# Input layout and queues, zeros for TensorE, and new hand-written orders in an attention and FFN kernel on 8 cores

## The chip, the cores and the metric

The kernel runs on the 8 cores of one Trainium2 chip, one launch, no traffic between the cores. The metric is the device time in microseconds of the slowest core. A change counts as measurable from about 2% on.

## What is computed

The input x is (2, 1024, 256) in float32. Each row is layer-normalized; from the result come a latent-attention branch and a quantized linear branch, and both are added to x.

```
xn = (x - mean) / sqrt(var + 1e-5)
q  = xn @ Wq                         # 16 heads of 16
k, v = (xn @ Wkv_down) @ Wk_up, (xn @ Wkv_down) @ Wv_up
q, k: 4 plain dims, 12 rotated by position (cos, sin)
attn = softmax(q k^T / 4, causal) v
ffn  = qdq(xn) @ qdq(Wffn)^T         # fp8 quantize and dequantize, by blocks of 128
out  = x + attn + ffn
```

## The kernel before

**Split of the work.** Core c takes batch c // 4 and 4 of the 16 heads (64 output columns). So every core loads the whole x of its batch (1 MB) and normalizes it whole: 8 tiles of 128 rows, worked on as 4 chunks of 2 tiles.

**Stages.** For a chunk c: `stats`/`aggr` (L523, L527, VectorE) take mean and variance of a tile, `root` (L446, ScalarE) the square root for the chunk, `recip`, `square`, `cube`, `rstd` (L531 to L545, VectorE) refine its inverse, `xn` (L550, VectorE) normalizes a tile. `xt` transposes the chunk on TensorE (L680) and copies it out of PSUM (ScalarE L453). `fold` (L668, copied by ScalarE at L441) multiplies the two k/v weights once; it waits for the DMA wkdv. `A` (L691) projects the chunk with the folded weights; it waits for wq, fold and xt. `prod` (L565 to L568, VectorE) multiplies by the rotation table, `sum` (L304) joins the sines, `rest` and `last` (L308, L313) split the float32 words into three bf16 parts, `dup` (L463, ScalarE) copies; `turn` (L708) transposes q or k of the chunk, copied out at L467 (ScalarE) or L584 (VectorE).

**Attention.** `s.i.u` (L725, L734) is one bank of scores of query tile i, of which VectorE takes the row maximum (`block_max`, L592), 36 in all. The scores use PSUM banks 0 to 2 in turn, so TensorE waits for the maximum of three units before. `max` and `low` (L600, L607, VectorE) turn the maxima of a stage into the two bf16 words of a shift, and `shift` (TensorE L745, ScalarE L482) puts them beside the queries. `t` (L756) computes the scores again, transposed and shifted, and ScalarE takes the exponential (L494), 36 in all; GpSimd's `mask` (L379) zeroes the diagonal; `pv` (L778) multiplies by v. `oev` (L503), `ot` (L787), `inv` (L614), `ot` (L620) end a stage. The five stages are tiles 0-1, 2-3, 4-5, 6 and 7.

**FFN.** For each chunk and for the weight ("w"): `amax` (L631), `scale` (L636), `qinv` (L641) on VectorE, `vq` (L387, GpSimd), `abs` (L475, ScalarE), `raise` (L320, `raise_magnitude`), `add` (L395), `round` (L410) on GpSimd, then `xdt` (L804, L509), `ffn` (L817, L652), `fadd` (L426, L428), and `out` (L326) adds everything.

**What sets the order.** Four strings, one for each engine (L100 to L129), list the steps in order of issue; every engine works its own list strictly in order, and semaphores between steps are counted from the lists. PSUM banks for T and the misc bank are assigned by the order of TensorE's list. A few kinds of step (`raise`, `rest`, `last`, `sum`, `turn`, `xt`, `out`) can stand in the list of either of two engines.

**Loads.** SP's queue issues five loads of x (tile 0, tile 1, then tiles 2-3, 4-5, 6-7; `X_LOADS`, L57), the FFN weight (L336) and a block of ones (L337). ScalarE's queue issues wkdv, wq and the table (L433 to L435). In DRAM x lies as 128 rows of 8 tiles, so a tile's 1 KB pieces stand 8 KB apart. TensorE starts with 7 multiplications of zeros (`warm.7`, L664).

Of the kernel before, what the change touches and what calls it, by code (L numbers as in the profile page):

```python
# [97 lines left out]

PE_STEPS = """  # L100
    warm.7 fold xt.0 A.0 xt.1 xt.2 A.1 A.2 turn.0.1 turn.0.0 xt.3 s.1.1 s.0.0 A.3 turn.1.0 turn.1.1 s.1.0 wt s.2.2
    s.3.3 turn.2.0 s.3.1 s.2.0 turn.2.1 s.3.0 s.2.1 s.3.2 shift.0 turn.3.0 s.5.4 t.0.0.2 t.0.0.0 s.4.4 s.5.1 s.5.5
    xdt.0 t.0.1.0 turn.3.1 shift.1 s.4.0 s.5.0 pv.0.0 s.5.2 t.1.0.0 t.1.0.2 pv.0.1 t.1.1.0 s.4.2 s.5.3 s.4.1 t.1.3.2
    ffn.0 s.4.3 t.1.2.2 t.1.3.0 s.6.3 t.1.2.0 pv.1.0 s.6.0 pv.1.1 s.6.6 pv.1.2 shift.2 pv.1.3 s.7.7 t.2.0.0 t.2.3.2
    t.2.2.0 s.6.5 s.6.4 t.2.0.2 s.6.2 ot.0 t.2.4.0 s.7.0 s.7.6 t.2.5.2 t.2.1.0 s.6.1 t.2.5.0 pv.2.0 t.2.3.0 t.2.2.2
    s.7.5 t.2.4.2 s.7.4 pv.2.1 xdt.1 pv.2.2 s.7.2 shift.3 pv.2.3 s.7.3 t.3.4.0 t.3.0.0 t.3.2.0 ot.1 pv.2.4 s.7.1
    pv.2.5 ffn.1 t.3.1.0 pv.3.0 t.3.5.0 shift.4 t.3.3.0 pv.3.1 t.3.6.0 pv.3.2 t.4.1.0 xdt.2 t.4.2.0 pv.3.3 t.4.0.0
    pv.3.4 t.4.3.0 pv.3.5 t.4.5.0 pv.3.6 ffn.2 t.4.7.0 t.4.6.0 pv.4.0 ot.3 pv.4.1 t.4.4.0 pv.4.2 xdt.3 pv.4.3 pv.4.4
    ffn.3 pv.4.5 pv.4.6 ot.2 pv.4.7 ot.4"""
ACT_STEPS = """  # L110
    fold root.0 root.1 root.2 xt.0 root.3 exp xt.1 val.0 xt.2 dup.0 abs.w val.1 abs.0 val.2 turn.0.1 dup.1 dup.2 xt.3
    turn.1.0 turn.1.1 val.3 dup.3 turn.2.0 turn.2.1 shift.0 t.0.0.2 t.0.0.0 xdt.0 t.0.1.0 turn.3.1 shift.1 t.1.0.0
    oev.0 t.1.1.0 t.1.0.2 t.1.3.2 t.1.2.2 t.1.3.0 t.1.2.0 abs.1 abs.2 shift.2 oev.1 t.2.0.0 t.2.3.2 t.2.0.2 t.2.2.0
    t.2.4.0 t.2.5.2 t.2.1.0 t.2.5.0 t.2.3.0 t.2.2.2 t.2.4.2 xdt.1 abs.3 shift.3 t.3.0.0 t.3.2.0 t.3.4.0 oev.2 t.3.1.0
    t.3.5.0 shift.4 t.3.3.0 t.3.6.0 t.4.1.0 t.4.2.0 t.4.0.0 xdt.2 t.4.3.0 oev.3 t.4.5.0 t.4.6.0 t.4.7.0 t.4.4.0 xdt.3
    oev.4"""
# [758 lines left out]
```

## Time and profile before

| | us |
|---|---|
| three runs: lowest, median, highest | 73.08, 73.58, 102.61 |
| the profiled execution, its own time | 73.41 |
| its span (first to last instruction, slowest core 7) | 71.6 |
| outside the span (73.41 - 71.6) | 1.8 |
| spans of the eight cores | 70.2 to 71.6 |
| busy: PE, DVE, POOL, ACT | 56.9, 48.9, 39.4, 39.7 |

A span counts from a core's first to its last instruction. PE is TensorE, DVE VectorE, ACT ScalarE, POOL GpSimd, SP the engine that only issues DMAs. Times inside are from the start of the span of core 7.

### The profile page before, as it was taken

What the parts mean: (1) busy time and instruction counts of PE and PEld (TensorE: products, weight loads), DVE (VectorE), ACT (ScalarE), POOL (GpSimd) and SP (SyncE); (2) the same over time, 40 slices, a digit from 0 to 9 for tenths busy, and PEclk for the clock granted to TensorE, in tenths of its full rate; (3) what the DMA queues carried; (4) which work ended last, traced back from release to release, by engine and by line L of the source; (5) the groups of instructions that cost most, each with busy time, mean ns of one, the idle gap of its engine ahead of it and who ended that gap; (6) DMA issues with size and microseconds to landing.
All of it is one profiled execution on the core that took longest, in us unless ns stands there. A gap on an engine that the chain in (4) does not pass through costs nothing.

```text
span 71.6 us, 1947 instructions; the slowest of 8 cores (70.2 to 71.6 us)
## 1 busy us (share of the span) xinstructions
PE 56.9 (79%) x729; PEld 35.2 (49%) x729; DVE 48.9 (68%) x142; ACT 39.7 (55%) x82; POOL 39.4 (55%) x59
## 2 busy tenths in 40 slices
PE   3991001599998699998999998999999969999920
PEld 1350001399895486645544733555525536564600
DVE  2030369974999997999999999599986840023260
...
DMA packets 2425, 1.84 MB, mean 26 GB/s; under 512 B 1512, under 2 KB 2024, under 8 KB 2408
## 3 DMA queue, kind: packets, MB, share of 16 engines
...
q8 instruction: 6, 0.10, 0.6%
q14 instruction: 3, 0.02, 0.1%
HBM read 1.46 MB, written 0.26 MB: 24 GB/s over the span
## 4 chain that ended last, share of the span: by engine, by line
DVE 42%; PE 39%; DMA 11%; issue 1%; ACT 1%; SPq 1%
DVE block_max L592 25%; DMA xs<-x 11%; PE ps L778 9%; PE ps L691 9%; PE ps L756 6%; PE ps L680 5%; DVE shift L607 5%; PE ps L734 2%; DVE stats L523 2%; PE ps L817 2%; DVE xn L550 2%; PE ps L787 2%; PE ps L708 1%; PE ps L725 1%; SPq L334 1%
## 5 line engine op out<-in xcount | busy, mean ns | idle before, releaser
L592 DVE TENSOR_REDUCE block_max<-ps 128x1 f32<-128x512 f32 (+2 forms) x36 | 22.8, 681 | 1.9 <-PE ps L734 1.9
L494 ACT ACTIVATE probs<-ps 128x512 f32<-128x512 f32 x36 | 19.9, 599 | 3.8 <-PE ps L756 2.6
L778 PE MATMUL ps<-probs,v_sb 128*17 128x128 f32 (+1 forms) x216 | 12.9, 313 | 0.0
L734 PE MATMUL ps<-qk 96*128 96x512 bf16 (+2 forms) x56 | 12.7, 304 | 0.2 <-DVE block_max L592 0.2
L756 PE MATMUL ps<-qk 104*128 104x128 bf16 (+1 forms) x108 | 12.3, 238 | 0.0
L680 PE MATMUL ps<-ident,xn 128*128 128x128 f32 x16 | 3.7, 391 | 7.7 <-DVE xn L550 7.7
L756 PEld LDWEIGHTS ps<-qk 104*128 104x128 bf16 x108 | 7.4, 97 | 4.0 <-issue 2.4
L379 POOL TENSOR_SCALAR_AFFINE_SELECT probs<-probs 128x512 f32<-128x512 f32 x8 | 5.0, 634 | 6.0 <-ACT probs L494 6.0
L691 PE MATMUL ps<-wfold,xt_sb 128*128 128x192 f32 x32 | 7.7, 402 | 0.8 <-ACT xt_sb L453 0.8
L523 DVE BATCH_NORM_STATS2 stats<-xs 128x6 f32<-128x256 f32 x8 | 3.3, 416 | 7.0 <-DMA xs<-x 7.0
L387 POOL TENSOR_TENSOR scaled<-w_sb,qinv 64x256 f32<-64x256 f32 x1 | 0.6, 606 | 13.2 <-DVE qinv L641 13.2
L691 PEld LDWEIGHTS ps<-wfold,xt_sb 128*128 128x128 f32 x32 | 6.7, 240 | 1.4 <-issue 1.1
L320 POOL TENSOR_SCALAR raised<-raised 128x512 f32<-128x512 f32 (+1 forms) x5 | 6.8, 1363 | 0.8 <-ACT raised L475 0.8
L680 PEld LDWEIGHTS ps<-ident,xn 128*128 128x128 f32 x16 | 2.9, 204 | 8.3 <-DVE xn L550 8.2
L734 PEld LDWEIGHTS ps<-qk 96*128 96x128 bf16 x56 | 5.0, 97 | 3.7 <-DVE block_max L592 1.7
L652 DVE TENSOR_TENSOR ffn_sb<-ps,unit_scale 128x256 f32<-128x256 f32 x4 | 1.7, 421 | 7.2 <-PE ps L817 7.1
L395 POOL TENSOR_TENSOR summed<-scaled,raised 128x512 f32<-128x512 f32 (+1 forms) x5 | 5.8, 1161 | 0.0
L467 ACT COPY qk<-ps 96x512 f32<-96x512 f32 x6 | 3.4, 584 | 4.0 <-PE ps L708 4.0
L387 POOL TENSOR_TENSOR scaled<-xn,qinv 128x512 f32<-128x512 f32 x4 | 4.1, 1037 | 2.5 <-DVE qinv L641 2.5
L778 PEld LDWEIGHTS ps<-probs,v_sb 128*17 128x17 f32 x216 | 3.8, 95 | 3.5 <-issue 1.2
L410 POOL TENSOR_TENSOR quantized<-summed,raised 128x512 bf16<-128x512 f32 x4 | 5.1, 1269 | 0.0
L725 PE MATMUL ps<-late_keys,ident_bf 128*128 128x128 bf16 (+2 forms) x16 | 4.5, 278 | 0.3
...
## 6 DMA issues: line engine op xcount, KB each, us to landing
...
out<-out_sb SPq DMA_DIRECT2D x3, 64.0 KB, 1.7
...
wkdv_sb<-wkdv ACTq DMA_DIRECT2D x1, 96.0 KB, 3.4
wfold<-wq ACTq DMA_DIRECT2D x1, 64.0 KB, 7.5
w_sb<-wffn SPq DMA_DIRECT2D x1, 64.0 KB, 8.2
qk<-ones SPq DMA_DIRECT2D x1, 64.0 KB
```

The source lines that it names most:

```text
L320: tensor_scalar(big, big, LEAST_RAISED, None, ALU.max).then_inc(raised_ready[c], 1)
L379: nc.gpsimd.affine_select(out=own, in_=own, compare_op=ALU.is_ge, fill=0.0, base=0, pattern=[[0, HG], [1, P]], channel_multiplier=-1).then ...
L395: nc.gpsimd.tensor_tensor(work_of(summed, c), work_of(scaled, c), work_of(raised, c), ALU.add)\
L410: nc.gpsimd.tensor_tensor(work_of(quantized, c), work_of(summed, c), work_of(raised, c), ALU.subtract).then_inc(rounded, 1)
L494: tbank_inc(nc.scalar.activation(probs[:, k % PR, h:h + heads, 0:n * P], ps[:, tbank(e), :].rearrange("p (h n) -> p h n", h=heads), ACT.Ex ...
L592: nc.vector.tensor_reduce(block_max[:, i, h:h + heads, max_slot(unit)], ps[:, b, :].rearrange("p (h n) -> p h n", h=heads), axis=AX.X, op= ...
L680: ins = nc.tensor.transpose(ps[:, tbank(e), (a * CT + t) * P:(a * CT + t + 1) * P], xn[:, c * CT + t, a * P:(a + 1) * P], ident[:, :])
L691: ins = nc.tensor.matmul(projection(c)[:, t, :], xt_sb[:, c, a, t * P:(t + 1) * P], wfold[:, a, :], start=(a == 0), stop=(a == EH - 1))
L725: nc.tensor.matmul(to, ident_bf[:, :], late_keys[:, :].unsqueeze(1).to_broadcast([P, heads, P]), start=True, stop=False, skip_group_check= ...
L734: ins = nc.tensor.matmul(to, qk[0:SPLIT_ROWS, 0, i // CT, h0 + k, q0:q0 + P], keys, start=not has_diagonal, stop=True, skip_group_check=True)
L756: ins = nc.tensor.matmul(ps[:, tbank(e), k * n * P:(k + 1) * n * P], qk[:, 1, j // CT, h0 + k, j % CT * P:(j % CT + 1) * P], qk[:, 0, i // ...
L778: ins = nc.tensor.matmul(ps[32 * h:32 * h + VC, O_BANK, at:at + n * P], v_sb[:, j, h, :], probs[:, k % PR, h, 0:n * P], start=(q == 0), st ...
```

## The change

- In DRAM, x is laid out by chunks: the 128 rows of a pair of tiles stand together, 2 KB a row. The five loads of x are the same pieces as before. On SP's queue nothing follows them until the last has landed; then the ones.
- ScalarE's queue issues wq, wkdv, the table and now also the FFN weight, in that order.
- TensorE multiplies zeros more often: 9 at the start, 6 behind `fold`, 8 that first wait for tile 1 of x and stand ahead of `xt.0`, and twice 2 behind `xt.0`: 27 instead of 7.
- All four orders are new. On VectorE the whole chain of chunk 0 (`recip.0` to `xn.1`, `amax.0`) now stands ahead of `stats.2`; before, `stats.2` stood ahead of `recip.0`. On ScalarE `xt.0` stands ahead of `root.1`. On GpSimd `vq.0` and `raise.0` stand ahead of `rest.0` and `last.0`.
- Steps change engines: VectorE takes `xt.2` (from ScalarE), `raise.1`, `raise.2`, `raise.3`, `last.1` and `sum.0`, `out.0`, `out.2` (from GpSimd) and gives up `sum.1`, `sum.3`, `rest.0`, `rest.2`, `out.3` (to GpSimd). `turn.2.1` is its copy instead of `turn.0.0`'s.
- Behind the last `shift` TensorE has 9 `t`, 12 `pv`, 3 `ffn`, 2 `xdt`, 3 `ot`; before it had 10, 14, 2, 2, 3.

```
 PE_STEPS = """
-    warm.7 fold xt.0 A.0 xt.1 xt.2 A.1 A.2 turn.0.1 turn.0.0 xt.3 s.1.1 s.0.0 A.3 turn.1.0 ...
+    warm.9 fold warm.6 warm.8.1 xt.0 warm.2 warm.2 A.0 xt.1 xt.2 A.1 turn.0.0 turn.0.1 A.2 s.1.1 s.1.0 s.0.0 xt.3
+    turn.1.0 turn.1.1 A.3 s.2.2 s.2.0 shift.0 s.3.3 s.3.2 t.0.0.2 t.0.0.0 t.0.1.0 s.3.0 s.3.1 turn.2.0 s.2.1 turn.2.1
...
+    pv.2.4 ot.1 pv.2.5 s.7.3 t.3.1.0 t.3.2.0 pv.3.0 xdt.2 pv.3.1 t.3.5.0 pv.3.2 shift.4 pv.3.3 t.3.6.0 t.4.0.0 ffn.2
+    pv.3.4 t.4.1.0 t.4.4.0 t.4.2.0 ot.2 pv.3.5 t.4.6.0 pv.3.6 xdt.1 t.4.3.0 pv.4.0 t.4.7.0 ffn.1 pv.4.1 pv.4.2 xdt.3
+    pv.4.3 t.4.5.0 ffn.3 pv.4.4 pv.4.5 ot.3 pv.4.6 pv.4.7 ot.4"""
 ACT_STEPS = """
-    fold root.0 root.1 root.2 xt.0 root.3 exp xt.1 val.0 xt.2 dup.0 abs.w val.1 abs.0 val.2 turn.0.1 dup.1 dup.2 xt.3
+    fold root.0 xt.0 root.1 abs.0 root.2 val.0 root.3 exp xt.1 dup.0 abs.w turn.0.0 turn.0.1 dup.1 val.1 val.2 xt.3
...
 DVE_STEPS = """
-    set stats.0 aggr.0 stats.1 aggr.1 stats.2 recip.0 stats.3 square.0 aggr.2 cube.0 stats.4 rstd.0 aggr.3 xn.0
-    stats.5 recip.1 xn.1 square.1 aggr.4 cube.1 aggr.5 stats.6 rstd.1 recip.2 stats.7 square.2 aggr.6 cube.2 xn.2
...
+    set stats.0 aggr.0 stats.1 aggr.1 recip.0 square.0 cube.0 rstd.0 xn.0 xn.1 amax.0 stats.2 scale.0 aggr.2 stats.3
+    qinv.0 aggr.3 stats.4 aggr.4 recip.1 stats.5 square.1 aggr.5 cube.1 stats.6 rstd.1 prod.0 aggr.6 recip.2 stats.7
+    amax.w aggr.7 square.2 xn.2 cube.2 sum.0 xn.3 recip.3 rstd.2 square.3 xn.4 scale.w cube.3 xn.5 rstd.3 qinv.w
+    amax.1 xn.6 xt.2 amax.2 xn.7 prod.1 amax.3 scale.3 scale.2 scale.1 qinv.2 qinv.1 qinv.3 prod.2 last.1 s.1.1 s.1.0
+    s.0.0 max.0 low.0 sum.2 prod.3 s.2.2 s.2.0 s.3.3 s.3.2 s.3.0 s.3.1 s.2.1 turn.2.1 max.1 raise.1 low.1 s.5.2 s.4.0
+    s.5.1 s.5.4 s.4.1 s.4.2 s.5.0 s.5.5 s.4.4 s.4.3 s.5.3 raise.3 max.2 turn.3.0 inv.0 ot.0 low.2 raise.2 wt s.6.2
+    s.6.5 s.6.0 s.6.6 s.6.3 s.6.4 ffn.0 s.7.6 s.6.1 s.7.1 max.3 s.7.0 s.7.2 low.3 s.7.4 s.7.7 out.0 s.7.5 inv.1 ot.1
+    s.7.3 max.4 low.4 ffn.2 inv.2 ot.2 ffn.1 ffn.3 out.1 out.2 inv.3 ot.3 inv.4 ot.4 out.4"""
 POOL_STEPS = """
-    vq.w sum.0 last.0 raise.w vq.0 add.w rest.1 raise.0 last.1 round.w last.2 rest.3 add.0 last.3 wsplit round.0
+    vq.0 raise.0 rest.0 last.0 vq.w add.0 sum.1 rest.1 raise.w add.w round.w vq.1 rest.2 sum.3 last.2 rest.3 round.0
...
         def _(sp):
             for k, (i0, n) in enumerate(X_LOADS):
-                sp.dma_start(xs[:, i0:i0 + n, :]..., x[:, i0 * EMBED:(i0 + n) * EMBED])\
-                    .then_inc(x_loaded[k], 16)
-            sp.dma_start(w_sb[:, :, :], wffn...).then_inc(wf_loaded, 16)
+                rows = x[i0 // CT * P:(i0 // CT + 1) * P, i0 % CT * EMBED:(i0 % CT + n) * EMBED]
+                sp.dma_start(xs[:, i0:i0 + n, :]..., rows).then_inc(x_loaded[k], 16)
+            sp.wait_ge(x_loaded[-1], 16)
...
         def _(act):
+            act.dma_start(wfold[:, :, 0:COLS], wq...).then_inc(wq_loaded, 16)
             act.dma_start(wkdv_sb[:, :], wkdv).then_inc(wkdv_loaded, 16)
-            act.dma_start(wfold[:, :, 0:COLS], wq...).then_inc(wq_loaded, 16)
             act.dma_start(table_sb[:, :, :], table).then_inc(table_loaded, 16)
+            act.dma_start(w_sb[:, :, :], wffn...).then_inc(wf_loaded, 16)
...
                 if e[0] == "warm":
+                    if len(e) > 2:
+                        pe.wait_ge(x_loaded[e[2]], 16)
```

## Rows read from the trace of the kernel before

**Rows 1.** The page: busy time, and the chain that ended last.

```profile
PE 56.9 (79%) x729; PEld 35.2 (49%) x729; DVE 48.9 (68%) x142; ACT 39.7 (55%) x82; POOL 39.4 (55%) x59
...
DVE 42%; PE 39%; DMA 11%; issue 1%; ACT 1%; SPq 1%
```

**Rows 2.** Spans and mean granted clock of two of the eight cores.

```profile
core 0: 70.2 us, clock 0.924
...
core 7: 71.6 us, clock 0.994
```

**Rows 3.** The chain in order of time: start, us, what.

```profile
57.07 1.04 DVE shift L607
```

**Rows 4.** VectorE in order of time: start, us, line, [idle before <- releaser].

```profile
7.74 0.43 DVE L523 BATCH_NORM_STATS2 stats<-xs 128x6 f32<-128x256 f32 x1 [3.44 <-DMA xs<-x]
8.20 0.18 DVE L527 BATCH_NORM_AGGREGATE moments<-stats 128x2 f32<-128x6 f32 x1
9.60 0.43 DVE L523 BATCH_NORM_STATS2 stats<-xs 128x6 f32<-128x256 f32 x1 [1.22 <-DMA xs<-x]
...
11.12 0.41 DVE L550 TENSOR_SCALAR xn<-xs,moments,rstd 128x256 f32<-128x256 f32 x1
...
17.12 0.43 DVE L565 TENSOR_TENSOR split<-ps,table_sb 128x256 f32<-128x256 f32 x1 [1.39 <-PE ps L691]
...
17.86 0.68 DVE L631 TENSOR_REDUCE amax<-xn 128x4 f32<-128x512 f32 x1
...
18.57 0.43 DVE L308 TENSOR_TENSOR split<-split 128x256 f32<-128x256 f32 x1
...
23.17 0.70 DVE L550 TENSOR_SCALAR xn<-xs,moments,rstd 128x256 f32<-128x256 f32 x1
...
35.02 0.67 DVE L584 COPY qk<-ps 96x1024 bf16<-96x1024 bf16 x1
```

**Rows 5.** Busy time by engine in three stretches of core 7 (us:us, length, PE, PEld, DVE, ACT, POOL).

```profile
9.60:30.00 20.40, 15.82 (x188) 13.27 (x188) 18.33 (x70) 9.30 (x22) 10.98 (x15) 1.00 0.01 4
30.00:58.20 28.20, 26.45 (x350) 14.19 (x342) 26.10 (x55) 21.26 (x41) 20.62 (x23) 1.00 0.01 2
58.20:68.30 10.10, 9.97 (x188) 5.79 (x188) 1.80 (x7) 6.75 (x15) 5.62 (x11) 1.00 0.07 16
```

**Rows 6.** TensorE in order of time, as rows 4.

```profile
1.24 3.17 PE L664 MATMUL ps<-zeros_bf 128*128 128x512 bf16 x7 [1.24 <-DVE zeros_bf L516]
4.34 1.22 PE L668 MATMUL ps<-wkdv_sb 64*128 64x128 f32 x4
12.30 1.11 PE L680 MATMUL ps<-ident,xn 128*128 128x128 f32 x4 [6.74 <-DVE xn L550]
14.18 2.90 PE L691 MATMUL ps<-wfold,xt_sb 128*128 128x192 f32 x8 [0.77 <-ACT xt_sb L453]
...
25.34 1.52 PE L691 MATMUL ps<-wfold,xt_sb 128*128 128x192 f32 x8
```

**Rows 7.** ScalarE in order of time, as rows 4.

```profile
8.41 0.30 ACT L446 ACTIVATE deviation<-moments,eps 128x2 f32<-128x2 f32 x1 [2.45 <-DVE moments L527]
```

**Rows 8.** DMA issues of the page: queue, count, KB each, us from issue to landing.

```profile
wkdv_sb<-wkdv ACTq DMA_DIRECT2D x1, 96.0 KB, 3.4
wfold<-wq ACTq DMA_DIRECT2D x1, 64.0 KB, 7.5
```

**Rows 9.** Two single microseconds of the loads on core 7, as rows 5; last columns clock, DMA share, GB/s.

```profile
4.00:5.00 1.00, 1.00 (x4) 0.66 (x4) 0.26 (x2) 0.18 (x1) 0.00 (x0) 1.00 0.29 68
...
7.00:8.00 1.00, 0.00 (x0) 0.00 (x0) 0.26 (x1) 0.00 (x0) 0.00 (x0) 1.00 1.09 379
```

**Rows 10.** GpSimd in order of time, as rows 4.

```profile
23.07 0.66 POOL L308 TENSOR_TENSOR split<-split 128x256 f32<-128x256 f32 x1 [0.41 <-DVE split L304]
...
52.92 1.49 POOL L320 TENSOR_SCALAR raised<-raised 128x512 f32<-128x512 f32 x1 [0.16 <-ACT raised L475]
...
56.80 1.27 POOL L410 TENSOR_TENSOR quantized<-summed,raised 128x512 bf16<-128x512 f32 x1
```

**Rows 11.** The five low steps (L607) in one row: duration min/median/max in ns.

```profile
L607 DVE TENSOR_TENSOR shift<-shift x5: 328/816/1111, 31.7 to 57.0; 128x8 bf16<-128x8 f32 x3, 128x4 bf16<-128x4 f32 x2
```

More of the change, by code:

```diff
@@ L100 @@
 PE_STEPS = """
[L101 to L109, printed above, removed]
-ACT_STEPS = """
-    fold root.0 root.1 root.2 xt.0 root.3 exp xt.1 val.0 xt.2 dup.0 abs.w val.1 abs.0 val.2 turn.0.1 dup.1 dup.2 xt.3
[L112 to L115, printed above, removed]
+    warm.9 fold warm.6 warm.8.1 xt.0 warm.2 warm.2 A.0 xt.1 xt.2 A.1 turn.0.0 turn.0.1 A.2 s.1.1 s.1.0 s.0.0 xt.3
@@ new lines @@
+    turn.1.0 turn.1.1 A.3 s.2.2 s.2.0 shift.0 s.3.3 s.3.2 t.0.0.2 t.0.0.0 t.0.1.0 s.3.0 s.3.1 turn.2.0 s.2.1 turn.2.1
+    xdt.0 s.5.2 s.4.0 shift.1 s.5.1 pv.0.0 s.5.4 t.1.2.2 t.1.0.0 t.1.2.0 s.4.1 s.4.2 t.1.0.2 s.5.0 pv.0.1 t.1.1.0
+    s.5.5 s.4.4 pv.1.0 s.4.3 t.1.3.0 t.1.3.2 s.5.3 ot.0 turn.3.0 pv.1.1 turn.3.1 pv.1.2 wt s.6.2 s.6.5 s.6.0 shift.2
+    pv.1.3 s.6.6 t.2.0.2 t.2.3.2 t.2.0.0 s.6.3 s.6.4 t.2.2.0 s.7.6 ffn.0 s.6.1 t.2.5.2 t.2.2.2 s.7.1 t.2.1.0 pv.2.0
+    t.2.4.2 t.2.5.0 s.7.0 s.7.2 t.2.4.0 s.7.4 t.2.3.0 pv.2.1 s.7.7 shift.3 pv.2.2 s.7.5 t.3.4.0 pv.2.3 t.3.0.0 t.3.3.0
@@ new lines @@
+    pv.2.4 ot.1 pv.2.5 s.7.3 t.3.1.0 t.3.2.0 pv.3.0 xdt.2 pv.3.1 t.3.5.0 pv.3.2 shift.4 pv.3.3 t.3.6.0 t.4.0.0 ffn.2
+    pv.3.4 t.4.1.0 t.4.4.0 t.4.2.0 ot.2 pv.3.5 t.4.6.0 pv.3.6 xdt.1 t.4.3.0 pv.4.0 t.4.7.0 ffn.1 pv.4.1 pv.4.2 xdt.3
+    pv.4.3 t.4.5.0 ffn.3 pv.4.4 pv.4.5 ot.3 pv.4.6 pv.4.7 ot.4"""
+ACT_STEPS = """
+    fold root.0 xt.0 root.1 abs.0 root.2 val.0 root.3 exp xt.1 dup.0 abs.w turn.0.0 turn.0.1 dup.1 val.1 val.2 xt.3
+    turn.1.0 turn.1.1 dup.2 abs.1 shift.0 val.3 dup.3 t.0.0.2 t.0.1.0 t.0.0.0 turn.2.0 xdt.0 shift.1 t.1.2.2 t.1.0.0
+    t.1.0.2 oev.0 t.1.1.0 t.1.2.0 abs.2 abs.3 t.1.3.0 t.1.3.2 turn.3.1 shift.2 oev.1 t.2.0.2 t.2.0.0 t.2.3.2 t.2.2.0
+    t.2.5.2 t.2.2.2 t.2.1.0 t.2.4.2 t.2.5.0 t.2.4.0 t.2.3.0 shift.3 t.3.0.0 t.3.3.0 t.3.4.0 oev.2 t.3.1.0 t.3.2.0
+    xdt.2 t.3.5.0 shift.4 t.3.6.0 t.4.0.0 t.4.1.0 t.4.2.0 t.4.4.0 oev.3 xdt.1 t.4.3.0 t.4.6.0 t.4.7.0 xdt.3 t.4.5.0
@@ L116 @@
     oev.4"""
 DVE_STEPS = """
-    set stats.0 aggr.0 stats.1 aggr.1 stats.2 recip.0 stats.3 square.0 aggr.2 cube.0 stats.4 rstd.0 aggr.3 xn.0
-    stats.5 recip.1 xn.1 square.1 aggr.4 cube.1 aggr.5 stats.6 rstd.1 recip.2 stats.7 square.2 aggr.6 cube.2 xn.2
-    rstd.2 aggr.7 xn.3 amax.w recip.3 xn.4 square.3 scale.w xn.5 qinv.w prod.0 cube.3 amax.0 rstd.3 rest.0 xn.6
-    scale.0 amax.2 qinv.0 prod.1 amax.1 prod.2 sum.1 sum.2 xn.7 turn.0.0 amax.3 s.1.1 s.0.0 rest.2 prod.3 sum.3 s.1.0
-    wt max.0 s.2.2 s.3.3 s.3.1 s.2.0 low.0 s.3.0 s.2.1 s.3.2 s.5.4 max.1 turn.3.0 low.1 s.4.4 s.5.1 s.5.5 s.4.0 s.5.0
@@ L123 @@
-    s.5.2 scale.2 scale.1 qinv.2 qinv.1 scale.3 s.4.2 s.5.3 s.4.1 s.4.3 s.6.3 max.2 s.6.0 low.2 ffn.0 s.6.6 qinv.3
-    s.7.7 s.6.5 s.6.4 s.6.2 s.7.0 s.7.6 s.6.1 inv.0 max.3 ot.0 s.7.5 s.7.4 low.3 s.7.2 s.7.3 inv.1 ot.1 s.7.1 max.4
-    ffn.1 low.4 ffn.2 inv.3 ot.3 out.1 ffn.3 inv.2 ot.2 out.3 inv.4 ot.4 out.4"""
+    set stats.0 aggr.0 stats.1 aggr.1 recip.0 square.0 cube.0 rstd.0 xn.0 xn.1 amax.0 stats.2 scale.0 aggr.2 stats.3
+    qinv.0 aggr.3 stats.4 aggr.4 recip.1 stats.5 square.1 aggr.5 cube.1 stats.6 rstd.1 prod.0 aggr.6 recip.2 stats.7
@@ L126 @@
+    s.7.3 max.4 low.4 ffn.2 inv.2 ot.2 ffn.1 ffn.3 out.1 out.2 inv.3 ot.3 inv.4 ot.4 out.4"""
 POOL_STEPS = """
-    vq.w sum.0 last.0 raise.w vq.0 add.w rest.1 raise.0 last.1 round.w last.2 rest.3 add.0 last.3 wsplit round.0
-    mask.0.0 mask.0.1 vq.1 mask.1.0 mask.1.1 vq.2 raise.1 raise.2 add.1 mask.2.0 round.1 mask.2.1 vq.3 add.2 raise.3
-    mask.3.0 add.3 round.2 fadd.0 round.3 out.0 mask.4.0 fadd.1 fadd.2 fadd.3 out.2"""
-OUT_STEPS = "out.0 out.1 out.3 out.2 out.4"
+    vq.0 raise.0 rest.0 last.0 vq.w add.0 sum.1 rest.1 raise.w add.w round.w vq.1 rest.2 sum.3 last.2 rest.3 round.0
@@ L134, in steps @@
+    mask.0.1 mask.0.0 add.1 vq.2 round.1 mask.1.0 vq.3 last.3 mask.1.1 add.3 add.2 wsplit round.2 mask.2.0 fadd.0
+    mask.2.1 mask.3.0 mask.4.0 round.3 fadd.1 fadd.2 fadd.3 out.3"""
+OUT_STEPS = "out.0 out.1 out.2 out.3 out.4"
 def steps(text):
@@ L333, in _ @@
             for k, (i0, n) in enumerate(X_LOADS):
-                sp.dma_start(xs[:, i0:i0 + n, :].rearrange("p t e -> p (t e)"), x[:, i0 * EMBED:(i0 + n) * EMBED])\
-                    .then_inc(x_loaded[k], 16)
-            sp.dma_start(w_sb[:, :, :], wffn.rearrange("n (a f) -> n a f", f=P)).then_inc(wf_loaded, 16)
+                rows = x[i0 // CT * P:(i0 // CT + 1) * P, i0 % CT * EMBED:(i0 % CT + n) * EMBED]
+                sp.dma_start(xs[:, i0:i0 + n, :].rearrange("p t e -> p (t e)"), rows).then_inc(x_loaded[k], 16)
+            sp.wait_ge(x_loaded[-1], 16)
             sp.dma_start(qk[SPLIT_ROWS:ALL_ROWS, 1, :, :, :].rearrange("p c h n -> p (c h n)").bitcast(F32), ones)\
@@ L857 @@
         maps.append({
-            "x": np.ascontiguousarray(x[b][:, features].reshape(TILES, P, EMBED).transpose(1, 0, 2)
-                                      .reshape(P, TILES * EMBED)),
+            "x": np.ascontiguousarray(x[b][:, features].reshape(CHUNKS, CT, P, EMBED).transpose(0, 2, 1, 3)
+                                      .reshape(CHUNKS * P, CT * EMBED)),
             "wq": np.ascontiguousarray(wq[features][:, by_pair].reshape(EH, P, COLS).transpose(1, 0, 2)
```

3 lines of the change are left out of this document (2 added, 1 removed).

## The prediction, made before the changed kernel ran

> **What bounds the kernel now.** I read the page's busy line and the chain first. TensorE is busy for 56.9 us of the 71.6 and VectorE for 48.9, and the chain is split between the two, 42% and 39%, with 11% of waiting for x [rows 1]. Then the order of time. VectorE gets tile 1 at 7.74 and tiles 2-3 at 9.60 [rows 4]. From 9.6 on it is busy for 18.33 of 20.4 us and then for 26.10 of 28.2 us, until the last `low` ends at 57.07 + 1.04 = 58.1; TensorE is at 26.45 of 28.2 in the second stretch [rows 3, 5]. From 58.2 to 68.3 TensorE alone sets the pace, 9.97 of 10.1 us [rows 5]. So there are three parts: a start that waits for x, a middle in which VectorE leads and TensorE is nearly as full, and a tail of TensorE. What is saved in the middle has to be saved on both engines.
>
> Two more facts matter. TensorE's first multiplications run at the lower level of its clock: the first projection of a chunk takes 2.90 us, the same eight instructions 1.52 us later on, although the column of the granted clock says 1.00 on core 7 for both [rows 6, 9]; that core has no record of the clock from early on. And core 0, whose mean clock is 0.924 against 0.994, has the shorter span [rows 2]: the slow start of the clock alone does not decide the end.
>
> **The start, part by part.** Landing times I take unchanged. The loads of x are the same five pieces; a row pitch of 8 KB did not stop 379 GB/s at 7 to 8 us, and at 4 to 5 us, with 68 GB/s, the DMA engines were busy for only 0.29 of the time [rows 9]. So something other than the layout made that hole. The bounds: if the hole goes, tiles 2-3 come some 3 us sooner (I allow 2 us for the end); if the FFN weight, now beside x on the other queue, disturbs, 0.3 us later.
>
> Chunk 0 on VectorE: statistics of tile 1 end at 8.38 and root.0 runs at 8.41 to 8.71, as now [rows 4, 7]. The four small steps are each about the length of an `aggr`, 0.16, in a row: 9.37. Two `xn` at 0.41, overlapping a little, end at 10.1; now the first starts at 11.12. `amax.0`, 0.6, ends at 10.7, and only then comes `stats.2`, 1.1 us later than the 9.60 of now [rows 4]. But the small steps, which between other work cost 0.3 us in all, the two `xn` (0.65) and `amax.0` (0.6), 1.55 us, are behind it instead of in the full stretch. Net: **-0.5 us**.
>
> TensorE's zeros: seven take 3.17 us, 0.45 each, at the lower level; at the upper level half, 0.22 [rows 6]. Nine end at 1.24 + 9 x 0.43 = 5.1. `fold` (1.22) ends at 6.3 if wkdv is there; six more end between 7.6 and 8.9. The eight that wait for tile 1 (7.74) end at 9.5 if all before went at the upper level or about 10.7 in between, and at 12.3 if none did. `xn.1` is ready at 10.1. I take it that the almost unbroken zeros bring the upper level before 7.7, so that they are nearly hidden and `xt.0` starts at 10.1 instead of 12.30. The transposes then take 0.65, the four zeros behind them lie under ScalarE's copy (0.77 of idle time now, [rows 6]), and A.0 runs from 11.5 to 13.0. `root.1` stands behind `xt.0` on ScalarE, so `recip.1` comes at 11.8, when VectorE has just done stats 2 to 4. With `stats.5`, `stats.6` and four small ones VectorE reaches `prod.0` at 13.2, and A.0 has just ended. Now it stands still for 1.39 us there, until 17.12 [rows 4].
>
> VectorE's idle time: 20.40 - 18.33 = 2.1 in the first stretch and 28.20 - 26.10 = 2.1 in the second, 4.2 us [rows 5]. In the first it is mostly that wait and those for a slow TensorE. In the second it waits for scores because TensorE is itself full. The upper clock level from `xt.0` on gives TensorE 1.4 us on A.0, about as much on `xt` and A.1, and 2.2 us of earlier start: some 5 us ahead, more than VectorE gains. I leave 1.3 us of idle time: **-2.9 us**. The bounds: none of the second stretch's goes (-1.5), all of both (-4.2).
>
> **Work that moves to VectorE.** Ahead of the last `low` it gains `xt.2` (a copy from PSUM of that size, 0.67 less overlap, 0.6), `last.1` (0.36) and `out.0` (0.25, about half an `xn`); it loses two `rest` at 0.36 to 0.4, one `sum` net (0.3) and one `ffn` (0.35; `ffn.1` moves behind) [rows 4]. Together -0.2. The three `raise` are new there: the trace has no such instruction on VectorE. On GpSimd one takes 1.49 [rows 10]. From below, it is no shorter than the half-sized `xn` of the same kind, 0.41; from above, it is a full 512-element instruction (0.67) that first waits for GpSimd's longest, 1.27: 1.94. That such waits exist the trace shows. The `xn` at 23.17 took 0.70 instead of 0.41 and ended at 23.87 beside GpSimd's 23.07 + 0.66 = 23.73; the last `low`, on 4 numbers a row, ran to 58.1 and GpSimd's `round` to 56.80 + 1.27 = 58.07 [rows 3, 4, 10]. GpSimd is busy for 20.62 of 28.2 us, 73%; without three raises (4.4 us) about 60% [rows 5]. So 0.6 for the work and 0.6 x half of 1.05 = 0.3 for the wait, 0.9 each: +2.7. The `low` steps gain from the same: five take 0.33 to 1.11, some 3.7 in all of which 2.9 is waiting [rows 11]; a quarter of that goes, -0.7. Sum: **+1.8 us**, bounds +0.1 and +5.0.
>
> The Trainium skill, "SBUF — State Buffer", section "Who interferes with whom", says that GpSimd and a VectorE `tensor_scalar` in a two-port mode, or a VectorE instruction with two SBUF inputs, exclude each other for the whole instruction. The rows of `xn` and `low` agree. By it every `raise` that meets a running GpSimd instruction waits that one out, which speaks against moving them; with no such rule the raises would cost 0.3 us less each and the sum would be 70.5.
>
> **The tail.** Behind the last shift stand one `t` and two `pv` less and one `ffn` more. In the tail 188 instructions take 9.97 us [rows 5], 0.053 each; 4 + 16 less and 12 more make 8 fewer, **-0.4 us**. ScalarE's 6.75 us there leave it room, and the end behind 68.3 (last copy, sums, store) stays.
>
> **Sum.** -0.5 - 2.9 + 1.8 - 0.4 = -2.0. The sum stands on the profiled execution: span 71.6 - 2.0 = 69.6, with 1.8 around it 71.4. That execution (73.41) lies 0.2 under the median of the runs (73.58). The figure for a median is 71.5; I give 71.4. Edits at nothing: the wait of SP for the last x (behind it stand only the ones, first used by the first `t` long after, and the stores of the end; nothing else waits on SP's queue), the FFN weight on ScalarE's queue (one more issue, long before a `root.0` at 8.4), and `raise.0` ahead of `rest.0` on GpSimd (1.5 us, under VectorE's `stats`, `amax.w`, `xn.2`, which stand ahead of `sum.0`; without that cover the first turn is late by as much).
>
> **Rivals.** *The zeros hold up xt.0 because wkdv is late: 75.8.* wkdv is now behind wq. As first of its queue it landed 3.4 us after issue; wq as second landed after 7.5 us, near 9 [rows 8], through the hole of 4 to 7 us. If the second place is what counts, wkdv comes at about 7.5. `fold` then ends at 8.7, TensorE has stood idle for 2.4 us and goes at the lower level, 14 zeros take 6.0 us, and `xt.0` starts at 14.7, 4.6 us later than I forecast. `root.1`, `recip.1` and all behind them wait: 71.4 + 4.6, of which 0.2 is absorbed. It decides from the point where `fold` plus 14 zeros end after 10.1; the change stops being a gain when wkdv lands past about 4.9 at the lower level (1.2 + 6.0 of work before 12.1, which is 10.1 plus the 2.0 gained) or 8.3 at the upper. For it: wq's 7.5. Against: ScalarE's first 64 KB are now wq's and could pass before 4 us. 
>
> *The raises wait at their upper bound: 73.5.* Three at 1.6 instead of 0.9, +2.1; the middle is then as long as now.
>
> *The hole in the loads goes with the new layout: 69.4.* x sooner by 3 us, 2 of it felt at the end.
>
> *TensorE stays full and the idle time remains: 72.8.* The second stretch's 26.45 of 28.2 speak for it, the 5 us ahead against.
>
> **How the numbers follow.** Forecast 0.50, late wkdv 0.17, raises 0.15, sooner x 0.08, idle time remains 0.10. The forecast's own range is 70.3 to 72.6. A measurement tells about 2%, 1.5 us, from no change: faster is below 72.1, slower above 75.05. Faster: 0.43 of the forecast's 0.50, 0.08 of sooner x, 0.02 of the last: 0.53. Slower: late wkdv 0.14 and 0.04 of the raises: 0.18. Same: 0.29. The range reaches into the rivals: 69.3 to 75.5.
>
> **What would show it.** Right: `xt.0` on the slowest core at 10 to 10.5; no wait over 0.5 us ahead of the first L565; A.0 under 1.6 us; the first maximum (L592) 2 us sooner than now; the three L320 on VectorE at 0.6 to 1.6 each; the last `low` near 56.5; the tail behind it 0.4 shorter. Wrong: a wait of TensorE's `fold` for wkdv beyond 6 us; zeros still running when `xn.1` is ready; the second stretch's idle time at 2 us or more; x landing at other times.

## The result, and the profile after

The changed kernel takes 76.2 us (75.88 to 76.52), the kernel before 73.33 (the median of four executions, one of which took 102.61) in the same comparison: ratio 1.041, 95% interval 1.030 to 1.052. It is slower by 4%, outside my range. The profiled execution took 75.88 with a span of 74.1 on core 6.

The chain of the changed kernel in order of time, from its start (start, us, what):

```profile
1.47 4.61 DMA wkdv_sb<-wkdv
6.12 1.22 PE ps L672 x4
7.34 5.86 PE ps L668 x14
13.67 0.59 ACT xt_sb L454
```

It no longer begins with x, but with wkdv: load, `fold`, then 14 multiplications of zeros, then the first chunk. TensorE in order of time on this core (start, us, line, [idle before <- releaser]), which answers to [rows 6]:

```profile
1.24 4.02 PE L668 MATMUL ps<-zeros_bf 128*128 128x512 bf16 x9 [1.24 <-DVE zeros_bf L517]
6.12 1.22 PE L672 MATMUL ps<-wkdv_sb 64*128 64x128 f32 x4 [0.86 <-DMA wkdv_sb<-wkdv]
7.27 5.93 PE L668 MATMUL ps<-zeros_bf 128*128 128x512 bf16 x14
13.04 0.60 PE L684 MATMUL ps<-ident,xn 128*128 128x128 f32 x4
13.47 1.03 PE L668 MATMUL ps<-zeros_bf 128*128 128x512 bf16 x4
14.40 1.54 PE L695 MATMUL ps<-wfold,xt_sb 128*128 128x192 f32 x8
18.69 0.66 PE L684 MATMUL ps<-ident,xn 128*128 128x128 f32 x4 [2.75 <-DVE xn L551]
...
21.37 2.77 PE L695 MATMUL ps<-wfold,xt_sb 128*128 128x192 f32 x8
```

`xt.0` starts at 13.0 instead of the 10.1 that I forecast. The zeros take 5.93 / 14 = 0.42 us each, the lower level of the clock (1.2 GHz). The granted clock shows 1.00 in this stretch on this core, as on core 7 before; the durations decide. Core 5 of the same execution, with a span of 69.8, shows the other outcome:

```profile
5.81 0.71 PE L672 MATMUL ps<-wkdv_sb 64*128 64x128 f32 x4 [0.94 <-DMA wkdv_sb<-wkdv]
6.45 3.19 PE L668 MATMUL ps<-zeros_bf 128*128 128x512 bf16 x14
9.48 0.60 PE L684 MATMUL ps<-ident,xn 128*128 128x128 f32 x4
```

The same 14 zeros, 0.23 each, at the upper level (2.4 GHz), and `xt.0` 3.6 us sooner. Its `fold` began only 0.3 us sooner, so most of this is the clock: from the start of `fold` to `xt.0` core 5 needs 3.67 us, core 6 needs 6.92. Core 0 shows a third outcome (the last row is one microsecond of it: busy time by engine, then granted clock, DMA share, GB/s):

```profile
7.18 0.71 PE L672 MATMUL ps<-wkdv_sb 64*128 64x128 f32 x4 [2.18 <-DMA wkdv_sb<-wkdv]
7.83 4.88 PE L668 MATMUL ps<-zeros_bf 128*128 128x512 bf16 x14
...
9.00:10.00 1.00, 1.00 (x4) 0.37 (x3) 0.93 (x4) 0.00 (x0) 0.00 (x0) 0.50 0.04 16
```

There the upper level had come before the hole, TensorE's wait between the nine zeros and `fold` (nine zeros in 3.77 us, `fold` in 0.71), and after a hole of 2.18 us it was lost again: the granted clock reads one half from 8 us on. Cores 3 and 4 do the same behind holes of 2.68 and 2.07 us. Core 5 had the upper level ahead of its hole too, and kept it through 0.94 us. Cores 1, 2, 6 and 7 were still at the lower level when their holes came (0.15, 0.24, 0.86 and 1.41 us), and their 14 zeros took 4.56 to 5.93 us. The spans of the eight cores differ by 4.3 us, where before they differed by 1.4. VectorE meanwhile had normalized chunk 0 long before; it waited twice for ScalarE, whose `root.0` stands behind `fold` and whose `root.1` behind `xt.0`:

```profile
4.30 0.18 DVE L528 BATCH_NORM_AGGREGATE moments<-stats 128x2 f32<-128x6 f32 x1
7.97 0.17 DVE L532 RECIPROCAL inverse<-deviation 128x2 f32<-128x2 f32 x1 [3.49 <-ACT deviation L447]
8.76 0.73 DVE L551 TENSOR_SCALAR xn<-xs,moments,rstd 128x256 f32<-128x256 f32 x2
...
14.48 0.17 DVE L532 RECIPROCAL inverse<-deviation 128x2 f32<-128x2 f32 x1 [2.66 <-ACT deviation L447]
...
21.06 1.55 DVE L551 TENSOR_SCALAR xn<-xs,moments,rstd 128x256 f32<-128x256 f32 x1
...
28.95 1.88 DVE L593 TENSOR_REDUCE block_max<-ps 128x2 f32<-128x512 f32 x3
```

The first maximum comes at 28.95, against 25.10 before. The last `low` ends at 60.6, the span at 74.1; before it was 58.1 and 71.6. The first row here is of the kernel before, the second of the changed one:

```profile
25.10 1.29 DVE L592 TENSOR_REDUCE block_max<-ps 128x2 f32<-128x512 f32 x2
...
60.45 0.17 DVE L608 TENSOR_TENSOR shift<-shift 128x4 bf16<-128x4 f32 x1
```

So the start lost 3.85 us, the middle (first maximum to last `low`) gained 33.0 - 31.7 = 1.3, and the tail is 13.5 in both. The sum, +2.5, is the whole difference of the spans.

The loads, which answer to [rows 8] (KB each, us from issue to landing):

```profile
xs<-x SPq DMA_DIRECT2D x3, 256.0 KB, 6.4
xs<-x SPq DMA_DIRECT2D x2, 128.0 KB, 2.5
...
wkdv_sb<-wkdv ACTq DMA_DIRECT2D x1, 96.0 KB, 4.6
wfold<-wq ACTq DMA_DIRECT2D x1, 64.0 KB, 2.7
```

These rows are of core 6, those of before of core 7, the slowest then; over all eight cores the pairs of x took 6.7 to 8.4 us before and take 6.0 to 7.2 now, wq 5.6 to 7.5 and now 2.6 to 3.7, and wkdv, which `fold` waits for, 3.0 to 4.3 and now 3.9 to 5.8 (and it is issued some 0.6 us later). The Trainium skill's "DMA: Bandwidth & Descriptors", section "Queues, rings and completion order", has every DMA engine consume the descriptors of one ring in their order. The trace agrees in this: the load that moved to second place lands later, the one that moved to first place sooner.

### The profile page after: what moved, and what is told of

Same layout as the page of the kernel before. It is cut to its first block, busy times and chain, and to the rows that moved or that the text cites. A ratio compares the mean times of both kernels' runs of the same rounds, so it can differ in the third digit from the quotient of the medians.

```text
span 74.1 us, 1987 instructions; the slowest of 8 cores (69.8 to 74.1 us)
## 1 busy us (share of the span) xinstructions
PE 62.8 (85%) x749; PEld 38.3 (52%) x749; DVE 49.8 (67%) x145; ACT 38.8 (52%) x81; POOL 35.8 (48%) x57
## 4 chain that ended last, share of the span: by engine, by line
PE 61%; DVE 25%; DMA 6%; ACT 2%; issue 2%; ACTq 1%
PE ps L782 12%; DVE block_max L593 11%; PE ps L760 10%; PE ps L668 8%; PE ps L695 8%; PE ps L738 7%; DMA wkdv_sb<-wkdv 6%; PE ps L712 4%; PE ps L684 3%; DVE xn L551 2%; PE ps L821 2%; PE ps L729 2%; PE ps L672 2%; DVE qk L585 2%; PE ps L791 2%
## 5 line engine op out<-in xcount | busy, mean ns | idle before, releaser
L668 PE MATMUL ps<-zeros_bf 128*128 128x512 bf16 x27 | 11.0, 585 | 1.2 <-DVE zeros_bf L517 1.2
L760 PE MATMUL ps<-qk 104*128 104x128 bf16 (+1 forms) x108 | 11.8, 237 | 0.2 <-ACT qk L483 0.2
L668 PEld LDWEIGHTS ps<-zeros_bf 128*128 128x128 bf16 x27 | 3.5, 137 | 6.9 <-issue 5.5
L684 PE MATMUL ps<-ident,xn 128*128 128x128 f32 x16 | 3.0, 317 | 3.9 <-DVE xn L551 3.9
L712 PE MATMUL ps<-ident_bf,split 128*32 128x128 bf16 x192 | 5.5, 243 | 0.0
L454 ACT COPY xt_sb<-ps 128x512 f32<-128x512 f32 x3 | 1.8, 586 | 6.9 <-PE ps L684 6.9
L712 PEld LDWEIGHTS ps<-ident_bf,split 128*32 128x32 bf16 x192 | 4.4, 109 | 1.3 <-issue 1.2
```

The costliest lines, as they stand in the source:

```text
L684: ins = nc.tensor.transpose(ps[:, tbank(e), (a * CT + t) * P:(a * CT + t + 1) * P], xn[:, c * CT + t, a * P:(a + 1) * P], ident[:, :])
L712: ins = nc.tensor.transpose(rows[:, at:at + P], parts[:, first * HEAD_DIM:(first + 2) * HEAD_DIM], ident_bf[:, :])
L760: ins = nc.tensor.matmul(ps[:, tbank(e), k * n * P:(k + 1) * n * P], qk[:, 1, j // CT, h0 + k, j % CT * P:(j % CT + 1) * P], qk[:, 0, i // ...
```

## The experiments

All of them were timed against the kernel before on the same chip (73.16, 73.16 and 73.08 us in the three groups); a ratio is to that kernel, with its 95% interval.

**Zeros off.** wkdv still second.

```
-    warm.9 fold warm.6 warm.8.1 xt.0 warm.2 warm.2 A.0
+    warm.9 fold xt.0 A.0
```

> The changed kernel without the 18 zeros behind the first nine (6, 8, 2 and 2 gone), all else as it is. Theory Z (the zeros between fold and xt.0, at the lower clock level, hold up xt.0, and everything behind it): xt.0 starts at about 9.5 us instead of 13.0 on the slowest core, and the time falls from 76.2 to 72.5 to 73.5. Rival O (the new orders with three more raises on VectorE cost the time, wherever xt.0 starts): the time stays at 75 to 76. Rival C (the zeros give back more by the clock than they cost): the time rises above 76.5.

75.0 us, ratio 1.028 (1.023 to 1.033). Only 1.2 better than with them, far from theory Z's range and at the lower end of rival O's; "Orders only" below speaks against rival O. `xt.0` starts at 8.1 to 10.2 on the eight cores, so the zeros do hold it up, but without them TensorE is slow for longer: A.0 takes 2.90 us on every core instead of 1.54.

**wkdv first.**

```
         def _(act):
-            act.dma_start(wfold...wq...).then_inc(wq_loaded, 16)
             act.dma_start(wkdv_sb[:, :], wkdv).then_inc(wkdv_loaded, 16)
+            act.dma_start(wfold...wq...).then_inc(wq_loaded, 16)
```

> The changed kernel with wkdv ahead of wq on ScalarE's queue. Theory L (wkdv behind wq lands at 5.4 to 7.3, fold and all behind it are late): fold starts at 5.1 instead of 6.1, xt.0 about 1 us sooner, the time 75.0 to 75.4. If the hole in TensorE's work between the nine zeros and fold is what keeps the clock low, then with it gone all cores behave as core 5 of the changed kernel (xt.0 at 9.5) and the time falls to 72 to 73. Rival (the zeros alone count, wkdv does not): 75.9 to 76.5.

71.62 us, ratio 0.982 (0.977 to 0.986): one exchanged pair of lines is worth 4.6 us, more than any of the three expectations. TensorE on its slowest core:

```profile
5.19 1.22 PE L672 MATMUL ps<-wkdv_sb 64*128 64x128 f32 x4
6.34 3.58 PE L668 MATMUL ps<-zeros_bf 128*128 128x512 bf16 x14
9.75 0.60 PE L684 MATMUL ps<-ident,xn 128*128 128x128 f32 x4
...
15.39 0.66 PE L684 MATMUL ps<-ident,xn 128*128 128x128 f32 x4 [2.74 <-DVE xn L551]
```

No hole ahead of `fold` on any core; the zeros change level early (3.58 us for 14 here, 0.26 each, and 3.19 or 3.20 on the other seven cores), and `xt.0` starts at 8.6 to 9.8 on all eight cores. The zeros still set that start. Chunk 0 was ready before them, at 7.83 + 0.73 = 8.56:

```profile
7.83 0.73 DVE L551 TENSOR_SCALAR xn<-xs,moments,rstd 128x256 f32<-128x256 f32 x2
```

**Loads only.** The new layout and queues with the orders and seven zeros of before; wkdv second.

```
-PE_STEPS, ACT_STEPS, DVE_STEPS, POOL_STEPS of the changed kernel
+PE_STEPS, ACT_STEPS, DVE_STEPS, POOL_STEPS of the kernel before
```

> The kernel before with only the loads changed: layout of x by chunks, the two queues in their new order, SP's wait. Orders and seven zeros as before. If the loads help by themselves (tile 1 at 3.7 to 4.7 instead of 4.1 to 7.7, tiles 2-3 no later than 8.3): 72.3 to 73.0 against 73.3. If the late wkdv costs in the old orders too: over 73.5. If landing only moves the end by tiles 2-3: 72.3.

72.56 us, ratio 0.993 (0.990 to 0.997): inside the first range. That the late wkdv costs here too shows only in "wkdv first, old orders".

**Orders only.** The loads of before; new orders, seven zeros.

```
-    warm.9 fold warm.6 warm.8.1 xt.0 warm.2 warm.2 A.0
+    warm.7 fold xt.0 A.0
```

> The kernel before with the new orders alone, seven zeros at the start, loads as before. Theory Z: without zeros ahead of xt.0 the orders are at worst neutral: 72.5 to 73.8. Rival O (the orders themselves cost): 75 or more.

73.92 us, ratio 1.012 (1.006 to 1.017), a little over the upper end of theory Z and far from rival O. The orders cost 0.8 us by themselves, not 2.9.

**wkdv first, zeros off.** The exchanged loads of "wkdv first" and, on TensorE:

```
-    warm.9 fold warm.6 warm.8.1 xt.0 warm.2 warm.2 A.0
+    warm.9 fold xt.0 A.0
```

> wkdv first on ScalarE's queue, and the 18 zeros behind the first nine gone. With wkdv first and the zeros the time was 71.6; with wkdv second and no zeros 75.0. If the zeros pay by the clock once fold is in time (theory K: they keep TensorE at the upper level from xt.0 to A.0 and past 14 us): 72.8 to 74, and every core stays at the lower level to beyond 20 us. If wkdv alone made the difference and the zeros only cost: 71.0 to 71.5.

73.05 us, ratio 0.999 (0.995 to 1.002): the zeros pay 1.4 us when `fold` is in time, and cost 1.2 when it is late. TensorE here has the first chunk at the lower level:

```profile
8.63 1.11 PE L684 MATMUL ps<-ident,xn 128*128 128x128 f32 x4 [2.22 <-DVE xn L551]
10.51 2.90 PE L695 MATMUL ps<-wfold,xt_sb 128*128 128x192 f32 x8 [0.77 <-ACT xt_sb L454]
```

**root.0 ahead of fold.** wkdv still second.

```
-    fold root.0 xt.0 root.1 abs.0
+    root.0 fold xt.0 root.1 abs.0
```

> The changed kernel, wkdv still second, with root.0 ahead of fold on ScalarE. root.0 waited for fold's copy (7.4) although both tiles' moments stood at 4.5 us. If the chain of chunk 0 behind root.0 is what the late wkdv delays: recip.0 at about 5.2 instead of 8.0 and the time falls by over 1 us, to 74 to 75. If the zeros behind fold are what holds xt.0 (theory Z): xt.0 stays at 13.0 on the slowest core, and the time at 75.8 to 76.4.

76.53 us, ratio 1.035 (1.026 to 1.044). `recip.0` came at 5.19 as wanted, `xt.0` at 12.74 on the slowest core. VectorE's wait of 3.49 us for ScalarE, the longest in the start, was worth nothing: TensorE came later anyway.

**Raises back on GpSimd.** wkdv first, all zeros.

```
 DVE: -raise.1, -raise.3, -raise.2
 POOL: +raise.1 ahead of add.1, +raise.3 ahead of add.3, +raise.2 ahead of add.2
```

> wkdv first, all zeros, and raise.1, raise.2, raise.3 back on GpSimd ahead of their add. The prediction priced a raise on VectorE at 0.9 us each and 2.7 in all. If VectorE bounds the middle: 1 to 2.5 us faster than 71.6, 69.2 to 70.6. If the middle is TensorE's by now (its wait for maxima is under 1 us in all): 71.4 to 72.0.

72.93 us, ratio 0.996 (0.993 to 0.999), 1.3 us slower than on VectorE. Both expectations were wrong, and so was my price. The line's own view, for the kernel with wkdv first:

```profile
L320 DVE TENSOR_SCALAR raised<-raised x3: 410/415/418, 33.5 to 42.7; 128x512 f32<-128x512 f32 x3
...
L608 DVE TENSOR_TENSOR shift<-shift x5: 158/170/436, 26.8 to 56.0; 128x8 bf16<-128x8 f32 x3, 128x4 bf16<-128x4 f32 x2
```

A raise takes 0.41 us on VectorE against 1.48 on GpSimd, and the five `low` lost nearly all of their waiting (median 170 ns, [rows 11] had 816). With the raises back the `low` steps stayed short as well (156 to 178 ns), so that loss of waiting belongs to the new order, not to the raises. How the 1.3 us divides between GpSimd's later `add` and `round` and what they release was not followed.

**Zeros behind A.0.** wkdv first.

```
-    warm.2 warm.2 A.0 xt.1
+    warm.2 warm.2 A.0 warm.12 xt.1
```

> wkdv first, and 12 more zeros in the 2.7 us in which TensorE waits between A.0 and xt.1. In all cores the granted clock fell to one half at 14.8 to 17.4 us and came back at 19.4 to 21.8. If that wait makes it fall: no core shows a fall there, A.1 and A.2 take 1.5 instead of 2.7 us each, and the time is 70.0 to 71.2. If the fall has another cause or VectorE covers it: 71.4 to 71.9.

70.74 us, ratio 0.965 (0.959 to 0.970), the fastest of all, and 3.5% under the kernel before. Busy time by engine from 19 to 20 us (last columns granted clock, DMA share, GB/s), first with wkdv first alone, then with these zeros:

```profile
19.00:20.00 1.00, 1.00 (x5) 1.00 (x4) 1.00 (x3) 0.00 (x0) 0.16 (x1) 0.50 0.00 0
```

```profile
19.00:20.00 1.00, 1.00 (x50) 0.89 (x48) 1.00 (x3) 0.21 (x1) 0.23 (x1) 1.00 0.00 0
```

In the second kernel, with TensorE kept busy between A.0 and `xt.1`, no core shows a fall before 66 us, and the projection behind it takes 1.47 instead of 2.77 us:

```profile
12.55 2.75 PE L668 MATMUL ps<-zeros_bf 128*128 128x512 bf16 x12
15.46 0.66 PE L684 MATMUL ps<-ident,xn 128*128 128x128 f32 x4
...
17.72 1.47 PE L695 MATMUL ps<-wfold,xt_sb 128*128 128x192 f32 x8
```

**More zeros first.** The changed kernel, wkdv second, with the hole filled.

```
-    warm.9 fold warm.6 warm.8.1
+    warm.14 fold warm.1 warm.8.1
```

> The changed kernel, wkdv still second, but 14 zeros ahead of fold and 1 behind it instead of 9 and 6, so that TensorE isn't idle while wkdv is on its way. Same number of zeros ahead of xt.0. If the hole between the zeros and fold is what keeps the clock low (theory H): the upper level comes at 4 to 7 us and stays, xt.0 starts at 9.3 to 10 on all cores and the time is 71.5 to 73. If it is the late wkdv as such that delays everything: 75.5 to 76.5.

72.82 us, ratio 0.995 (0.991 to 1.000). Same wkdv, same count of zeros, 3.4 us faster. On the slowest core:

```profile
1.24 5.79 PE L668 MATMUL ps<-zeros_bf 128*128 128x512 bf16 x14 [1.24 <-DVE zeros_bf L517]
6.96 0.71 PE L672 MATMUL ps<-wkdv_sb 64*128 64x128 f32 x4
7.60 2.12 PE L668 MATMUL ps<-zeros_bf 128*128 128x512 bf16 x9
9.88 0.66 PE L684 MATMUL ps<-ident,xn 128*128 128x128 f32 x4 [0.17 <-DVE xn L551]
```

`fold` starts later than the 6.12 of the changed kernel, and `xt.0` 3.2 us sooner. The edit gives back 3.4 of the 4.6 us, but it does two things: it fills the hole, and it takes five zeros from behind the wait for wkdv (nine are left of 14), by estimate 5 x 0.24 = 1.2 us at the upper level. No run separates the two. On cores 1 and 2 a hole of 1.16 and 1.04 us remained, behind 14 zeros that had already sped up (4.48 and 4.81 us); `fold` then took 0.71 us and the nine zeros 2.12, as on the cores without one. A hole behind the rise of the clock did no harm there.

**wkdv first, old orders.** As "Loads only", with the pair of loads exchanged as above.

> The orders and seven zeros of before, with all the new loads but wkdv ahead of wq. With wkdv second these orders took 72.56. In them fold has no zeros behind it and ScalarE's first root waits for tiles at 7 us or so, so wkdv at 5 to 7.4 should hardly matter: 72.2 to 72.7. If wkdv second costs in any order: under 72.0.

71.43 us, ratio 0.978 (0.971 to 0.985). It is 1.1 under "Loads only": wkdv second costs that much even with no zeros behind `fold`. That is the second expectation, under 72.0, and not the first, 72.2 to 72.7. And it is as fast as the new orders with their zeros (71.62).

**xn ahead of prod.0.** "Zeros behind A.0" with 4 zeros instead of 12.

```
-    rstd.1 prod.0 aggr.6 ... square.2 xn.2 cube.2 sum.0 xn.3 recip.3
+    rstd.1 xn.2 xn.3 prod.0 aggr.6 ... square.2 cube.2 sum.0 recip.3
```

> e8 with xn.2 and xn.3 ahead of prod.0 on VectorE and 4 zeros instead of 12 between A.0 and xt.1. TensorE's wait of 2.7 us there was for xn.3, which stood behind prod.0, two stats and amax.w. xt.1 should start at 13.4 instead of 15.4. If TensorE's total bounds the rest: 1 to 2 us faster than 70.7. If VectorE bounds up to the first maxima: 70.2 to 70.8. A version meant to beat both.

72.45 us, ratio 0.992 (0.988 to 0.996): slower by 1.7 than the version that it was built on. The wait had only moved:

```profile
12.81 0.66 PE L684 MATMUL ps<-ident,xn 128*128 128x128 f32 x4
16.76 1.11 PE L684 MATMUL ps<-ident,xn 128*128 128x128 f32 x4 [3.29 <-DVE xn L551]
17.67 2.77 PE L695 MATMUL ps<-wfold,xt_sb 128*128 128x192 f32 x8
```

Three cores kept the upper level through these 3.29 us and have spans of 68.1, 68.5 and 68.5; the five on which it fell have 69.5 to 70.2. The eight cores of "Zeros behind A.0" have 67.6 to 69.0, so even where the clock stayed up the new place of `xn` shows no gain. The edit changed the order and the number of zeros together; neither was run alone. The time is that of the slowest core.

**Layout only.** The kernel before with x by chunks.

```
-                sp.dma_start(xs..., x[:, i0 * EMBED:(i0 + n) * EMBED])
+                rows = x[i0 // CT * P:(i0 // CT + 1) * P, i0 % CT * EMBED:(i0 % CT + n) * EMBED]
+                sp.dma_start(xs..., rows)
```

> The kernel before with x laid out by chunks and nothing else. The prediction had it at no effect (landing times unchanged). With all the new loads tile 1 landed at 4.0 to 4.8 on every core instead of 4.1 to 7.7, and the old orders took 72.56 against 73.16. If the layout does that: tile 1 at 4.0 to 4.8 and 72.4 to 72.8. If it is that nothing else follows x on SP's queue: tile 1 up to 7 us on some cores and 73.0 to 73.3.

72.09 us, ratio 0.985 (0.977 to 0.994). Its loads of x:

```profile
xs<-x SPq DMA_DIRECT2D x3, 256.0 KB, 6.8
xs<-x SPq DMA_DIRECT2D x2, 128.0 KB, 3.1
```

These rows are of core 6. With the same queues as before, the pairs land after 6.1 to 6.8 us over the eight cores (median 6.2) against 6.7 to 8.4 (7.3), the single tiles after 2.5 to 3.1 (2.85) against 2.7 to 4.7 (3.8). The layout alone gives 1.0 us, 0.6 to 2.3% by the interval, below either expected range.

## Why the prediction was wrong

**The step that failed** is the sentence that "I take it that the almost unbroken zeros bring the upper level before 7.7", with its condition "if wkdv is there". The exchange of wkdv and wq stood in my sum at nothing. It measured 4.6 us. wkdv landed at 5.4 to 7.3 us, the nine zeros had ended by 5.3, and on seven of eight cores the zeros behind `fold` ran wholly or partly at the lower level, in front of `xt.0`: either the clock had not risen when the hole came, or it fell in it. "wkdv first" (71.62) and "More zeros first" (72.82) divide the loss: 3.4 for the hole together with the five zeros behind the wait, 1.2 for the late `fold` that is left, about the 1.1 of the old orders. I had this as a rival, at 75.8 with a chance of 0.17, by the very wq of [rows 8] that landed after 7.5 us; I gave it too little. Its mechanism was right; wkdv came sooner than its 7.5, and `xt.0` at 13.0 instead of its 14.7, but the clock stayed low as it said. Its support from the DMA engines' turns was weaker than I wrote: the Trainium skill's "DMA: Bandwidth & Descriptors", section "Queues, rings and completion order", lets an engine drain a whole packet, typically some 9 to 17 descriptors, in one turn, so a turn for every short piece does not follow. And the mean clocks of cores 0 and 7 that I compared [rows 2] are no evidence on the slow start, since core 7's column reads 1.00 where its eight instructions take 2.90 us.

**Landing times unchanged**: wrong, and the row that I leaned on, 379 GB/s at one microsecond [rows 9], said nothing of the microseconds before it. The layout was worth 1.0 us. I had priced it as a rival, with 0.08 and 2 us.

**The start.** Forecast `xt.0` 10.1 and `prod.0` 13.2; with wkdv first 9.75 and 12.69 on the slowest core. The numbers agree by luck. In my chain x set `xt.0`: statistics at 8.38, `xn.1` at 10.1, the zeros hidden. Measured, the statistics ended at 4.93, `root.0` stood behind `fold` until 6.71, `xn.1` was ready at 8.56, and the zeros ended last, the very thing that I had listed as a sign of being wrong. What I did not see either is the next wait: `xt.1` stands behind A.0 and needs `xn.3`, which stands behind `prod.0`. TensorE is idle for 2.7 to 3.0 us there in every kernel with this order and no zeros in that place, and with wkdv first the granted clock falls once more on all eight cores, between 14 and 18 us. So the first maximum came 0.4 us sooner than before (24.72), not 2. "Zeros behind A.0" gives 0.9 of it back.

**The raises.** Forecast 0.9 us each with a range of 0.41 to 1.94; measured 0.41, the lower end: 1.2 in all instead of 2.7. I took the middle because GpSimd is busy for most of the time; where they stand now none of the three met a running instruction. The waits did not vanish: the `xn` at 21.06 in the changed kernel took 1.55 instead of 0.41 and ended at 22.61, beside a GpSimd `add` that ran to 22.46:

```profile
21.20 1.26 POOL L395 TENSOR_TENSOR summed<-scaled,raised 128x512 f32<-128x512 f32 x1
```

The Trainium skill's "SBUF — State Buffer", section "Who interferes with whom", says that GpSimd and a VectorE instruction in a two-port mode block each other for the whole instruction. The trace agrees in that this `xn` ended only 0.15 us behind the `add`, and not in full: its own 0.41 us do not fit behind the recorded end of the `add`, though spans on GpSimd are rough.

**The low steps and idle time.** I had 0.7 us off the five `low`; their median fell from 0.82 to 0.17. The idle time was to give 2.9 us, from 4.2 to 1.3, the largest term of the sum. With wkdv first VectorE's rows, which answer to [rows 5], are

```profile
9.60:30.00 20.40, 15.86 (x177) 12.36 (x176) 18.93 (x68) 10.40 (x24) 12.69 (x17) 0.92 0.02 4
30.00:56.20 26.20, 24.90 (x356) 14.20 (x354) 23.93 (x51) 18.67 (x38) 16.59 (x21) 1.00 0.02 5
```

so 1.47 + 2.27 = 3.7 us of it were left and 0.5 gone. That term failed as well, and "idle time remains", my rival at 0.10, had its mechanism right. The middle (first maximum to last `low`) did shrink, from 33.0 to 31.4, but by less work on VectorE, whose busy time in it fell from 30.5 to 28.7 us: the `raise` and `low` steps were shorter than I had them.

**The tail.** Forecast -0.4; it stayed at 13.5 us. TensorE is behind its list when the last `low` ends: in the kernel with wkdv first, `low` ends at 56.14 and its `shift` starts at 56.98.

**The sum.** With wkdv first the span is 69.6, my 69.6. That is agreement by errors that cancel: my start was 1.6 us too short (first maximum 23.1, measured 24.7), my middle 2.0 too long (33.4, measured 31.4), my tail 0.4 too short. Taken apart, layout 1.0 and the rest of the loads 0.7 (72.09 to 71.43, with intervals that overlap) explain the gain there, and new orders plus zeros nothing (71.43 against 71.62). In the changed kernel their zeros turn wkdv's place from a cost of 1.1 into one of 4.6.

**What stays open.** When the clock rises differs from core to core and from run to run (the nine zeros took 3.42 to 4.02 us in one execution), and the runs show no cause. Core 1 of the changed kernel had a hole of only 0.15 us, and its 14 zeros took 5.17 us; without any hole they took 3.2 to 3.6. And some holes cost the upper level while a longer one did not (3.29 us on three cores of "xn ahead of prod.0"). How much of the 3.4 us is the hole and how much the five zeros was not tried. Why x lands sooner in the new layout: the runs show that it does, not where in the memory. The layout in the new orders by itself was not tried.
